# Shared experts by 512-token quarters with weights stationary, in an unrolled loop of 127 expert slots

**Trace summary.** The page is one execution under the profiler, slowest core; times in us unless marked ns, Lnnn a source line. Parts: engine busy times, 40 slices in busy tenths (PEclk is TensorE's granted clock), DMA queues, the critical chain, the costliest instruction groups (busy, mean ns, idle before and its releaser), DMA issues.

```text
span 1124.8 us, 23298 instructions
## 1 busy us (share of the span) xinstructions
PE 1091.4 (97%) x7090; PEld 889.7 (79%) x7090; DVE 911.3 (81%) x1754; ACT 892.5 (79%) x1591; POOL 341.0 (30%) x348
## 2 busy tenths in 40 slices
PE   6999998999999999999999999999979999999998
PEld 4787887889999999999999999999955555555555
DVE  7779998797888788788878878887866877888877
ACT  4786998877777777777777777777769999999997
POOL 2000013333233333333333333333207888700000
PEclk9999999899999999999999999999989999999999
DMA  9813055889888988888898888889759999901401
GB/s 360 262 54 95 23 204 188 329 290 308 301 285 286 307 288 265 324 304 278 286 309 282 286 307 299 277 291 309 269 174 212 163 154 164 140 19 48 142 1 38
DMA packets 97408, 250.92 MB, mean 223 GB/s; under 512 B 11600, under 2 KB 32208, under 8 KB 96976
## 3 DMA queue, kind: packets, MB, share of 16 engines
q1 hardware_dynamic: 77904, 195.77, 50.6%
q0 software_dynamic: 19456, 54.54, 20.0%
HBM read 190.96 MB, written 59.31 MB: 222 GB/s over the span
## 4 chain that ended last, share of the span: by engine, by line
PE 83%; ACT 8%; issue 3%; DVE 2%; DMA 1%; ACTq 0%; DVEq 0%
PE psum L937 69%; PE psum L1077 5%; PE psum L1165 4%; ACT ph L905 3%; PE psum L1090 2%; ACT pf L903 2%; DMA sraw<-wshared 1%; PE psum L980 1%; PE psum L1168 0%; DVE sw_r L1479 0%; ACT osb L893 0%; PE psum L1191 0%; ACT v_r L883 0%; DVE pl L1591 0%; ACT bits L649 0%
## 5 line engine op out<-in xcount | busy, mean ns | idle before, releaser
L1474 DVE TENSOR_TENSOR ew_r<-eraw,ew_r 128x512 fp32r<-128x512 f32 (+1 forms) x256 | 245.2, 958 | 74.1 <-ACT ew_r L780 63.2
L937 PE MATMUL psum<-ph,v_r 128*65 128x512 f32 (+3 forms) x640 | 218.5, 390 | 0.4
L1591 DVE TENSOR_TENSOR pl<-pf,ph 128x1024 fp32r<-128x1024 f32 (+1 forms) x160 | 176.2, 1117 | 52.4 <-ACT ph L905 49.4
L780 ACT ACTIVATE ew_r<-eraw 128x512 fp32r<-128x512 f32 (+1 forms) x256 | 215.9, 843 | 2.8 <-issue 2.8
L937 PE MATMUL psum<-ew_r,xT_r 128*128 128x256 f32 x1536 | 215.9, 290 | 0.3 <-DVE xT_r L1484 0.3
L544 POOL COPY idx_now<-table 128x1 uint32 (+1 forms) x128 | 76.4, 597 | 460.9 <-DVE chosen L1495 329.0
L937 PE MATMUL psum<-sw_r,xst_r 128*128 128x256 f32 x1536 | 215.6, 290 | 0.4
L937 PEld LDWEIGHTS psum<-ew_r,xT_r 128*128 128x128 f32 x1536 | 192.5, 192 | 12.3 <-DVE xT_r L1484 0.5
L937 PEld LDWEIGHTS psum<-sw_r,xst_r 128*128 128x128 f32 x1536 | 192.2, 191 | 1.5 <-DVE sw_r L1479 1.4
L546 POOL DMA_INDIRECT xg<-xn_dram,idx_now x128 | 139.7, 1092 | 99.5 <-POOL idx_now L544 96.1
L810 ACT ACTIVATE h_r<-psum 128x128 fp32r<-128x128 f32 x256 | 71.1, 278 | 121.7 <-PE psum L1090 121.7
(11 more groups left out here) (169 smaller groups left out, 1597.2 us busy)
## 6 DMA issues: line engine op xcount, KB each, us to landing
eraw<-wexperts SPq DMA_DIRECT2D x128, 768.0 KB, 6.2
y_dram<-ysb SPq DMA_DIRECT2D x128, 256.0 KB, 5.3
sraw<-wshared SPq DMA_DIRECT2D x8, 768.0 KB, 7.2
v_dram<-vals SPq DMA_DIRECT2D x4, 1040.0 KB, 4.6
vraw<-v_dram SPq DMA_DIRECT2D x8, 520.0 KB, 7.3
reg_b<-x SPq DMA_DIRECT2D x4, 1024.0 KB, 9.5
xn_dram<-reg_b SPq DMA_DIRECT2D x4, 1024.0 KB, 6.7
xT_dram<-xnT SPq DMA_DIRECT2D x16, 256.0 KB, 4.0
```

Of the source, the lines that this page charges most:

```text
L780: act.activation(ew_r[f % 2][:, 0, cols], eraw[:, f % 4, cols], ACT.Copy).then_inc(done, 1)
L937: mm = pe.matmul(dst, lhs[a], rhs[b], start=first and n == 0, stop=last and n == 2)
L1474: dve.tensor_tensor(ew_r[f % 2][:, 1, cols], eraw[:, f % 4, cols], as_f32(ew_r[f % 2][:, 0, cols]), ALU.subtract).then_inc(done, 1)
L1591: dve.tensor_tensor(pl[:, n % 4, :, o:CH], pf[:, n % 4, :, o:CH], as_f32(ph[:, n % 4, :, o:CH]), ALU.subtract).then_inc(p_low, 1)
```

**Old kernel.**

| | before |
| --- | --- |
| median of the runs | 1128.42 us |
| the profiled execution | 1126.6 us, its span 1124.8 us |
| PE busy | 1091.4 us (97%), 7090 matmuls |
| PE weight loads | 889.7 us (79%) |
| VectorE busy | 911.3 us (81%), 1754 instructions |
| ScalarE busy | 892.5 us (79%), 1591 instructions |
| moved by DMA | 250.92 MB, 223 GB/s over the span |
| chain that ended last | PE 83%, ACT 8%, issue 3%, DVE 2%, DMA 1% |

**Reference program.**

```python
def attention(x, ...):                       # 8 heads of 64
    xq, xk, xv = (x + xx * x_q) @ Wq.T, (x + xx * x_k) @ Wk.T, (x + xx * x_v) @ Wv.T
    qb, kb = 2 * schmitt_bits(xq) - 1, 2 * schmitt_bits(xk) - 1
    attn = softmax(where(causal, qb @ kb.T, -inf))
    xo = attn @ sigmoid(xv)
    return emb1 * xo + emb0 * (1 - xo)

def ffn(x, ...):
    combine = top4_weights(x @ Wr.T + 0.5 * dom + router_bias)        # [2048, 64]
    h = silu(einsum('nd,edf->enf', x, Wg)) * einsum('nd,edf->enf', x, Wu)
    out = einsum('enf,efd->nd', h * combine.T[:, :, None], Wd)
    for i in range(2):
        out = out + (silu(x @ Sg[i]) * (x @ Su[i])) @ Sd[i]
    return out

xn = layernorm(x)
return x + attention(xn, ...) + ffn(xn, ...)
```

**Change tried.** The loop over slots is written out slot by slot. A shared expert is now done for a quarter of the tokens (512) at a time: a unit is one shared expert on one quarter, 32 units in all, four slots each. The gate and up weights are stationary and the 512 tokens stream, so that the hidden rows come out already transposed; each slot does one of the four contraction steps. The down product of a group of four shared experts on one tile is added up in PSUM, so that a tile's partial sum is made in two halves, the second added to the first through DRAM. The gate and up weights of a unit are loaded and split again for each quarter. The 128th slot has no routed expert. Down products start at slot 16; the last 16 of them are done at the start of the attention. The attention's waits for the end of the stage before are spread over its first steps.

```diff
+FULL = (K * N + E * (P - 1)) // P        # 127
+UNITS = NCH * NS                         # 32
+UNIT = SLOTS // UNITS                    # 4
+HALF = NS // 2
+CHUNK_SLOT = {DC * q + d: NS * DC * q - 2 + d for q in range(NCH) for d in range(DC)}
+CHUNK_SLOT.update({0: -1, 1: -1, 2: 0, 3: 1})
+LATE_TILES, LATE_READS = {2: 29, 5: 30, 8: 31}, {1: 28, 4: 29, 7: 30, 10: 31}
 # queue
-            def load_shared(u):
-                sp.dma_start(sraw[u % 2][:, :], wshared[u]).then_inc(sw_in[u % 2], 16)
+            def load_unit(k):
+                sp.dma_start(sraw[k % 2][:, :], wshared[k % NS][:, UP]).then_inc(su_in[k % 2], 16)
+            def load_residual(v):
+                tile, second = shared_tile(v)
+                at_least(sp, sh_read, v)
+                if second:
+                    sp.wait_ge(part_out, 16 * (v - HALF + 1))
+                    sp.dma_start(xt[:, :], part_dram[tile]).then_inc(xt_in, 16)
+                else:
+                    sp.dma_start(xt[:, :], x[tile * P:(tile + 1) * P, :]).then_inc(xt_in, 16)
+            def store_part(v):
+                sp.wait_ge(part_ok, v + 1)
+                sp.dma_start(part_dram[shared_tile(v)[0]], psh[:, :]).then_inc(part_out, 16)
 # TensorE
-            def down_shared(y, f, tile):
...
+            def up_shared(s):
+                k, d = s // UNIT, s % UNIT
+                if d == 0:
+                    pe.wait_ge(su_low, k + 1)
+                    at_least(pe, h_ok[1], k)
+                if k % NS == 0:
+                    pe.wait_ge(st_low, k // NS * DC + d + 1)
+                for j in range(2):
+                    part = slice((2 * d + j) * F, (2 * d + j + 1) * F)
+                    mm = in_parts(psum[:, 2 + j, :], [su_r[k % 2][:, a, part] for a in range(2)],
+                                  [xst_r[:, b, d, :] for b in range(2)], d == 0, d == DC - 1)
+                mm.then_inc(sx_ps, 1)
+            def down_shared(j):
+                v, n = j // HALF, j % HALF
+                g, t = v // HALF, v % HALF
+                u = g % 2 * HALF + n
+                pe.wait_ge(hT_low[1], g * HALF + n + 1)
+                pe.wait_ge(sd_low, u + 1)
+                if n == 0:
+                    at_least(pe, sh_read, v)
+                in_parts(psum[:, 7, :], [hT_r[:, g % 2, n, a, t * P:(t + 1) * P] for a in range(2)], [sd_r[u][:, b] for b in range(2)],
+                         n == 0, n == HALF - 1).then_inc(sh_ps, 1)
-            def step(base, f, i):
...
+            def step(s):
+                if s < FULL:
+                    pe.wait_ge(x_low, s + 1)
+                    pe.wait_ge(eup_low, s + 1)
+                    up(s)
+                if s:
+                    down_expert(s - 1)
+                if s + 1 < FULL:
+                    transpose_tokens(s + 1)
+                up_shared(s)
+                if s >= HALF * UNIT:
+                    down_shared(s - HALF * UNIT)
+                if s < FULL:
+                    transpose_hidden(s)
-            pe.wait_ge(y_ok, SLOTS)
-            pe.wait_ge(sh_read, NT)
+            scores(0, 0)
+            pe.wait_ge(h_ok[1], UNITS)
+            scores(0, 1)
+            late_tile(UNITS - HALF)
 # VectorE (ScalarE makes the high parts in the same order)
+            def step(s):
+                k, phase = s // UNIT, s % UNIT
+                if s + 1 < FULL:
+                    expert_low(s + 1, UP, eup_exp, eup_low)
+                if s < FULL:
+                    hidden(s)
+                if phase == 0 and k >= 5:
+                    shared_out(k - 5)
+                if s + 1 < FULL:
+                    tokens_low(s + 1)
+                    routing_share(s + 1)
+                if phase == 0 and k:
+                    shared_hidden_low(k - 1)
+                if s + 1 < FULL:
+                    expert_low(s + 1, DOWN, edn_high, edn_low)
+                if phase == 1 and k >= 5:
+                    base_row(k - 5)
+                if phase == 2 and k + 1 < UNITS:
+                    unit_low(k + 1)
+                for c in range(DC * NCH):
+                    if s == CHUNK_SLOT[c]:
+                        chunk_low(c)
+                if phase == 3 and k < NS:
+                    down_low(k)
+                if phase == 3:
+                    shared_hidden(k)
+                if s < FULL:
+                    hidden_low(s)
```

More of the change, by code:

```diff
@@ L94, in loop @@
         self.base, self.n = outer + trips * per_trip, 0
[L97 to L106, removed]
+CHUNK_SLOT = {DC * q + d: NS * DC * q - 2 + d for q in range(NCH) for d in range(DC)}
+CHUNK_SLOT.update({0: -1, 1: -1, 2: 0, 3: 1})
+DOWN_SLOT = {u: UNIT * u + 3 for u in range(NS)}
+LATE_TILES, LATE_READS = {2: 29, 5: 30, 8: 31}, {1: 28, 4: 29, 7: 30, 10: 31}
 def build(nc, x, wqkv, cols, rows, wr, te1, te2, wshared, wexperts, out):
@@ L231, in build @@
[L231 to L234, removed]
+            sraw.append(sb("sraw1", [P, DC * 2 * F], phase=middle))
+            sgs = sb("sgs", [P, CH], phase=middle)
+            hs = sb("hs", [P, CH], phase=middle)
+            sd_r = {u: sb(f"sd_r{u}", [P, 2, D], F32R, middle) for u in range(4)}
@@ new lines, in build @@
+            sb("space0", [P, 1312], phase=middle)
+            xst_r = sb("xst_r", [P, 2, DC, CH], F32R, middle)
+            ew_r.append(sb("ew_r1", [P, 2, WCOLS], F32R, middle))
+            hT_r = sb("hT_r", [P, 2, HALF, 2, CH], F32R, middle)
+            sd_r[6] = sb("sd_r6", [P, 2, D], F32R, middle)
+            h_r = sb("h_r", [P, 2, P], F32R, middle)
+            hb = sb("hb", [P, F], phase=middle)
+            sg = sb("sg", [P, F], phase=middle)
+            sdraw = sb("sdraw", [P, D], phase=middle)
@@ L236, in build @@
+            ysb = sb("ysb", [P, 2, D], phase=middle)
+            su_r = [sb(f"su_r{b}", [P, 2, DC * 2 * F], F32R, middle) for b in (1, 0)][::-1]
+            sd_r[7] = sb("sd_r7", [P, 2, D], F32R, middle)
+            sb("space1", [P, 32], phase=middle)
+            psh = sb("psh", [P, D], phase=middle)
+            xt = sb("xt", [P, D], phase=middle)
+            sd_r.update({u: sb(f"sd_r{u}", [P, 2, D], F32R, middle) for u in (4, 5)})
         with ExitStack() as end:
@@ L284, in build @@
         proj_ps, v_read = sem("proj_ps"), sem("v_read")
-        sw_in = [sem(f"sw_in{b}") for b in range(2)]
+        su_in, sd_in, xtile_in = [sem(f"su_in{b}") for b in range(2)], sem("sd_in"), [sem(f"xtile_in{b}") for b in range(2)]
         ew_in = [sem(f"ew_in{r}") for r in range(4)]
@@ L427, in _ @@
             store_bits(0, NCH - 1)
+            sp.wait_ge(mixed, NG)
+            load_unit(1)
             store_bits(1, 0)
-            sp.wait_ge(mix_low, NG)
-            load_shared(1)
+            sp.wait_ge(mix_low, NG - 1)
+            load_down(0)
             store_bits(1, 1)
@@ L442, in load_head @@
                 sp.dma_start(vraw[:, hh].rearrange("p t v -> p (t v)"), v_dram[h].rearrange("p t v -> p (t v)")).then_inc(head_in[hh], 16)
-            def step(base, f, i):
-                s = base + f
-                if not isinstance(s, int) or s + 4 < SLOTS:
+            def step(s):
+                if s + 4 < FULL:
                     sp.wait_ge(edn_low, s + 1)
-                    if isinstance(s, int) and s == 0:
+                    if s == 0:
                         sp.wait_ge(eup_low, 1)
[L450 to L454, removed]
-                    store_bits(1, NCH - 1)
[L456 to L461, removed]
+                    load_expert(s + 4, s % 4)
+                if s == 0:
+                    for c in (2, 3):
+                        sp.wait_ge(st_low, c - 1)
+                        load_chunk(c)
+                    sp.wait_ge(su_low, 1)
+                    load_unit(2)
+                    store_bits(1, NCH - 1)
+                if s % UNIT == 3 and (s + 9) // UNIT < UNITS:
+                    sp.wait_ge(su_low, (s + 9) // UNIT - 1)
+                    load_unit((s + 9) // UNIT)
+                for c in range(4, DC * NCH):
+                    if s == CHUNK_SLOT[c - 2] + 1:
+                        sp.wait_ge(st_low, c - 1)
+                        load_chunk(c)
+                for u in range(1, NS):
+                    if s == DOWN_SLOT[u - 1] + 1:
+                        sp.wait_ge(sd_low, u)
+                        load_down(u)
+                if s == NS:
                     for b in range(NBITS):
                         sp.wait_ge(bits_out[b], bits_stored(b))
+                    load_residual(0)
+                if s == SLOTS - 1:
+                    sp.wait_ge(edn_low, FULL)
+                    sp.wait_ge(eup_low, FULL)
+                    sp.wait_ge(st_low, DC * NCH)
                     sp.wait_ge(v_out, 16 * NCH)
@@ L467, in step @@
                     load_head(0, 1)
[L468 to L488, removed]
+                if s:
+                    sp.wait_ge(y_ok, s)
+                    sp.dma_start(y_slots[s - 1], ysb[:, (s - 1) % 2, :]).then_inc(y_out[(s - 1) % 2], 16)
```

(284 more changed lines are left out.)

195 lines of the change are left out of this document (46 added, 149 removed).

**Forecast.** The prediction took TensorE to bound the slots, with VectorE limiting the first 16. Its terms, 28 + 2.6 + 11 - 8.4 + 3 - 6 - 3 = 27 us saved, gave 1101 us, range 1088 to 1117.

**Outcome.** Change in run time: +2.2%.

The changed kernel takes 1152.35 us (four runs, 1148.9 to 1154.62) beside 1128.16 us for the kernel before on the same chips: a ratio of 1.0223, 95% interval 1.0205 to 1.0241, so 2.2% slower. The forecast was 1101 us, with a range of 1088 to 1117.

The account below looks back on a forecast made before the run.

Parts of the forecast that it names:

- TensorE bounds the slots, and VectorE at 81% has room left: Slots: TensorE busy all 315.00 us from 500 to 815, 4.91 us a slot; VectorE (81%), ScalarE, DMA have room.
- A slot saves 0.22 us: Each of 128 slots: 0.11 us from six 512-column up products, 0.11 us from the dropped shared transpose; 28 us together.
- The first 16 slots are worth 11 us, of which VectorE takes back 6: First 16 slots: dropping the shared down product saves 16 x 0.70 = 11 us; VectorE's splits and passes cost about 6.
- Late products cost 8.4 us on the path in the attention: Start of attention: twelve of the put-off down products return on nearly always busy TensorE, costing 8.4 us.
- the change of stage gains 3: Between slots and attention: four late products fill the gap and the waits shrink, gaining about 3 us.
- DMA gives back 3 us for bursts: Slots: some 0.2 MB more a slot brings 290 GB/s to roughly 345; another 3 us given back for bursts.
- transfers hold every slot: Slots: restreamed weights and doubled sums delay expert loads, 5.0 us a slot, kernel near 1138 us; chance of slower 0.07.
- the forecast's signs: Whole kernel: gains from slots, 128th expert half, first 16 slots, stage change; losses from late products, VectorE, DMA bursts.
- 2.6: 128th slot: the missing expert half is worth 1.51 + 0.70 + 0.35 = 2.6 us.

**Why the prediction was wrong.**

The forecast was 27 us less than before; the kernel took 24 us more. The main cause: the change made TensorE's part of a slot shorter, and the order of work on VectorE took that back. With the 128x128 split of the expert's hidden rows moved ahead of the wide splits in VectorE's program, and nothing else, the kernel took 1128.26 us instead of 1152.35. The other cause lies 170 us behind the slots: one wait of 14.8 us for the gathered expert rows. With the addition that waits there alone moved later in VectorE's program, the kernel took 1138.83 us, and with both edits 1113.83 us.

- *TensorE bounds the slots, and VectorE at 81% has room left.* The first half was right for the kernel before. The second is the step that failed. The busy share is an average; what matters is what stands ahead of the piece that TensorE waits for. The expert's hidden split, 0.28 us, had about half a us to spare, and the change put a 1.23 us pass in front of it in one slot of four, and further passes in others. VectorE was 83% busy in the slots of the changed kernel (260 of 315 us), and over the whole span TensorE still lost 28.0 us in 48 waits, of which the move of that one split left 3.2 us in 5. The Trainium skill ("TensorE: Matmul & The Clock Gate", section "Architectural detail: the array is 16× 32×32, not 1× 128×128") says that ScalarE and VectorE run their queues strictly first in, first out; the timelines agree, the small split starting right behind the wide one, at 413.40 us, with TensorE idle.
- *A slot saves 0.22 us.* The mechanism was right, the size too large: a slot without a wait took 4.76 us against 4.91, so 0.15 us. Nearly all of it is the transpose that went away (0.11 us). Six products of 512 columns took 1.48 us where twelve of 256 took 1.51: halving the number of matmuls and weight loads at the same number of columns gave 0.03 us, not 0.11.
- *The first 16 slots are worth 11 us, of which VectorE takes back 6.* With the 0.22 us of each slot that makes 8.5 us, and the gain was near it: from the first to the seventeenth slot the changed kernel took 83.3 us (190.26 to 273.57) and the kernel before 90.3 (188.80 to 279.11), so 7.0 less. That was in part luck, since neither ran these slots at the prices of the sum: 5.64 us a slot before instead of 4.91, and 5.21 after, where 4.0 us of TensorE and a sixteenth of the 6 us, 4.4, were counted. The waits took back more than the 6 us here too: from the fifth to the seventeenth slot the changed kernel needed 58.7 us, 4.89 us a slot, where one without a wait took 4.25; with both edits it was 4.74. From the seventeenth slot to the last product of the stage it took 561.4 us against 553.9 before, and with both edits 540.8. That VectorE would limit the first slots was foreseen; that its order would stop TensorE all along the stage was not.
- *Late products cost 8.4 us on the path in the attention, and the change of stage gains 3.* The first was near: with both edits the attention, from the first scores to the end, took 296.7 us against 290.6, 6.1 more. The second had the wrong sign: from the last product of the slots to the first scores it was 2.8 us against 1.2. The last shared hidden rows now go through ScalarE and VectorE twice in between, and TensorE's weight loads wait 3.0 us for the values of the first head; which of the two sets the 2.8 us is not shown.
- *What the prediction left out: who waits for the late products' results.* They were priced as TensorE's work alone. But the tiles finished late are those whose sums POOL needs first, and the program loads no sums before all are stored; the gathers started at 874 instead of 844 us and came 14.8 us too late for VectorE. Moving the one addition that waits gave 13.5 us. So the late products cost some 20 us in all (13.5 + 6.1), 6 of them as work.
- *DMA gives back 3 us for bursts; as a rival, transfers hold every slot.* The traffic rose nearly as forecast (from 300 to 780 us 326 GB/s, and 339 with both edits, against 294 before; 345 were forecast), and the kernel became slower, but not by the reloaded weights: with the loads of 30 of the 32 units left out it took 1153.0 us. The part of the traffic that the doubled partial sums make was not taken out by itself. The small term came out near its size, though only in the kernel with both edits, where the reloading costs 4 us.

With both edits the forecast's signs come out. Of the 13 us that are left above 1101, about 10 lie in the slots, which gave 22 us (644.2 before, 622.0 with both edits) where 28 + 2.6 + 11 - 6 - 3 = 33 were counted; a gain of 0.15 us a slot where 0.22 were counted would alone make 9 us of that in 128 slots. The rest lies about the attention, which with its approach lost 8 us where 5 were counted.

**What to carry to other kernels.**

When work is moved between tiles of different size, write down for each in-order engine what now stands ahead of the piece that the bounding engine waits for, slot by slot over the whole period; an engine at 80% can stop one at 100%. A wait in the profile without a releaser that returns at a fixed period can be a matter of order, as 43 of the 48 were here, and the cheapest test is to swap two instructions; a late transfer can show in the same way, as one wait of 1.05 us did in the kernel with both edits. When a product is put off, follow its result to the last reader before counting only the work that was moved.

**What the runs showed of the hardware.**

The wait in the attention also lowered TensorE's clock. The granted clock around it, in the changed kernel (length, engines' busy us, clock, DMA share, GB/s):

```profile
1001.00:1017.00 16.00, 3.25 (x15) 1.46 (x13) 1.20 (x4) 5.38 (x6) 9.43 (x6) 0.67 0.83 117
1017.00:1030.00 13.00, 10.83 (x49) 6.32 (x51) 9.29 (x11) 6.63 (x9) 0.00 (x0) 0.75 0.00 0
```

With TensorE busy for 3.25 of 16 us the granted clock was at its lower level (1.2 GHz) for a part of that stretch and of the next, when work had come back. What that cost is not shown: cutting the wait by 11.0 us (14.8 to 3.8), by moving the addition later, gave 13.5 us between the medians and 8.8 us between the two profiled spans (1150.5 and 1141.7 us). The run with the later addition, where TensorE was busy for 9.24 of the 13 us from 1017 to 1030, still had a clock of 0.74 there.

A DMA share of 0.98 at 339 GB/s in the slots of the kernel with both edits was nearly free: taking 25 GB/s away there changed the kernel by 4 us. So a share near 1 is not by itself a sign that transfers set the time; nor does it say how much more can be moved, since at the change from projections to slots the share was 0.99 at 368 GB/s before (215 to 235 us). The Trainium skill ("Perfetto Trace Analysis", section "Roofline") puts the sixteen DMA engines of a core at about 435 GB/s together; the trace of the kernel before comes near it but stays below, with 418 GB/s from 210 to 220 us.
